# The order behind the last score tile written out by hand, with the first pair's last MLP moved into it, in a four-layer DiT-style block on one core

## The edit

Item 44's up projection, GELU and down projection leave slots 122 and 123 and run behind slot 127. Its norm and modulation stay in slot 121. The engine loops of TensorE and ScalarE end at slot 127, and what follows is a written list. In it the last pair's value product is split in two (`apply_last_probs8`): the part with slot 126's exponents comes first, in a pair of banks, and the part with slot 127's later. Pieces of item 44's up projection stand between these steps; items 45, 46 and 47 follow, each down projection behind the next item's up projection where there is one, and the split of item 45's up projection goes. The banks of the scores are opened to the list. VectorE and GpSimd keep their loops over virtual slots, with the new table of slots. As slot 122 has no GELU any more, slot 123 becomes a shared slot.

```diff
@@ -101,12 +101,10 @@
 
 
 
+TAIL = range(ITEMS - 4, ITEMS)
 TAIL_NORM = {ITEMS - 3: SLOTS - 2, ITEMS - 2: SLOTS + 2, ITEMS - 1: SLOTS + 5}
-TAIL_UP = {ITEMS - 3: SLOTS, ITEMS - 2: SLOTS + 3, ITEMS - 1: SLOTS + 5}
-TAIL_GELU = {ITEMS - 3: SLOTS + 2, ITEMS - 2: SLOTS + 4, ITEMS - 1: SLOTS + 5}
-TAIL_DOWN = {ITEMS - 3: SLOTS + 4, ITEMS - 2: SLOTS + 6, ITEMS - 1: SLOTS + 6}
-
-SPLIT = ITEMS - 3
+TAIL_UP = {ITEMS - 4: SLOTS + 1, ITEMS - 3: SLOTS + 3, ITEMS - 2: SLOTS + 4, ITEMS - 1: SLOTS + 5}
+TAIL_DOWN = {ITEMS - 4: SLOTS + 4, ITEMS - 3: SLOTS + 5, ITEMS - 2: SLOTS + 6, ITEMS - 1: SLOTS + 7}
 
 
 def mlp_slot(i):
@@ -196,7 +194,7 @@
 
 
 def gelus_at(n):
-    return [i for i in MLP_ITEMS if TAIL_GELU.get(i, up_slot(i)) == n]
+    return ups_at(n)
 
 
 def downs_at(n):
@@ -289,13 +287,13 @@
             for u in range(2):
                 place(("up", i, u), among=(at[u],))
         else:
-            for u in range(F if i in GLU_MLP else 1 if i == SPLIT else 2):
+            for u in range(F if i in GLU_MLP else 2):
                 place(("up", i, u))
         if n in QUAD:
             act += TABLES
 
     place(("mod", 0))
-    for n in range(START, END):
+    for n in range(START, SLOTS):
         if n - 2 in WIDE_NO:
             pe = max(pe, probs[n - 2])
             place(("heads", n - 2), 2)
@@ -339,8 +337,6 @@
             place(("ctx_norm", CTX_NORM_AT[n]))
         if n in CTX_PROJ_AT:
             place(("ctx_proj", CTX_PROJ_AT[n]))
-        if n >= SLOTS and pair_end(n - 3):
-            place(("o8", n - 3))
         for i in norms_at(n):
             place(("norm", i))
         for m in wide_qk_at(n):
@@ -356,7 +352,7 @@
                 place_up(n, i)
         for i in narrow_qk_at(n):
             place(("qk8", i))
-        if n < SLOTS and pair_end(n - 3):
+        if pair_end(n - 3):
             place(("o8", n - 3))
         for i, part in wide_v_at(n):
             place(("v", i, part))
@@ -365,11 +361,38 @@
         for i in results_at(n):
             if not among_narrow(i):
                 place(("out", i))
-        if up_slot(SPLIT) + 2 == n:
-            place(("up", SPLIT, 1), among=[r for r in range(BANKS) if r != places["up", SPLIT, 0][0][0]])
         for i in ups_at(n):
             if not among_narrow(i):
                 place_up(n, i)
+
+    pe = max(pe, dve)
+    place(("turned", LAST, 0))
+    place(("turned", LAST, 1))
+    probs[LAST] = act
+    for r in range(RING_AT):
+
+        there[r], free[r] = None, pe
+
+    place(("heads8", LAST), 2)
+    place(("o8", LAST - 2))
+    place(("up", TAIL[0], 0))
+    pe = max(pe, probs[LAST])
+    place(("up", TAIL[0], 1))
+    place(("o8", LAST))
+    place(("back8", LAST_ITEM))
+    place(("norm", TAIL[-2]))
+    place(("up", TAIL[1], 0))
+    place(("out", LAST_ITEM))
+    place(("up", TAIL[1], 1))
+    place(("out", TAIL[0]))
+    place(("norm", TAIL[3]))
+    for u in range(2):
+        place(("up", TAIL[2], u))
+    place(("out", TAIL[1]))
+    for u in range(2):
+        place(("up", TAIL[3], u))
+    place(("out", TAIL[2]))
+    place(("out", TAIL[3]))
     return places
 
 
@@ -965,14 +988,13 @@
                 nc.scalar.copy(v64[e % 2][:, b, 8 * half:8 * half + 8, 0:HALF],
                                ring(("v", i, part)).rearrange("p (h d) -> p h d", d=HALF)).then_inc(v64_ready, 1)
 
-            for n in range(START, END):
+            for n in range(START, SLOTS):
                 if n - 3 in ROPE_NO:
                     take_back(n - 3)
                 if n - 1 in QUAD:
                     exponents(n - 1, 0)
                 for i in back8_at(n):
-                    if i != LAST_ITEM:
-                        take_back8(i)
+                    take_back8(i)
                 if n in SHARED_NO:
                     shift_last(n)
                 if n - 1 in QUAD:
@@ -981,7 +1003,7 @@
                     take_back(n - 2)
                 for i in early_norms_at(n):
                     modulate(i)
-                if pair_end(n - 2) and n - 2 != LAST:
+                if pair_end(n - 2):
                     copy_heads8(n - 2)
                 if n == min(CTX_NORM_AT):
                     act.wait_ge(rest_loaded, 16)
@@ -1005,6 +1027,14 @@
                 for i in gelus_at(n):
                     if not among_narrow(i):
                         gelu(i)
+            for half in range(2):
+                exponents(LAST, half)
+            gelu(TAIL[0])
+            modulate(TAIL[-2])
+            gelu(TAIL[1])
+            gelu(TAIL[-2])
+            modulate(TAIL[-1])
+            gelu(TAIL[-1])
 
         @block.vector
         def _(dve):
@@ -1111,7 +1141,8 @@
 
                 dve.wait_ge(heads_ready, QUAD_NO[LAST] + 1)
                 dve.wait_ge(o8_turned, PAIR_NO[LAST] - 1)
-                nc.vector.tensor_copy(heads8[PAIR_NO[LAST] % 2][:], ring(("heads8", LAST))[:, 0:W]).then_inc(last_heads8_copied, 1)
+                nc.vector.tensor_copy(heads8[PAIR_NO[LAST] % 2][:].rearrange("p (b n) -> p b n", b=NB),
+                                      ring_pair(("heads8", LAST))[:, :, 0:P]).then_inc(last_heads8_copied, 1)
 
             def take_last_back8():
                 e = ATT_ITEM[LAST_ITEM]
@@ -1296,6 +1327,22 @@
                                       v64[e % 2][:, b, 4 * q + h, :], start=True, stop=True)
                 last.then_inc(heads_ready, 1)
 
+            def apply_last_probs8(v):
+
+                k, (i, q) = QUAD_NO[LAST], QUAD[LAST]
+                e = NARROW_ITEM[i]
+                if v == 0:
+                    await_place(("heads8", LAST))
+                    pe.wait_ge(v8_ready, e + 1)
+                dst = ring_pair(("heads8", LAST))
+                pe.wait_ge(probs_ready, 2 * (k - 1 + v) + 2)
+                cols = slice(9 - 9 * v, 9 - 9 * v + GROUP)
+                for b in range(NB):
+                    for r in range(4):
+                        last = mm(dst[GROUP * r:GROUP * r + GROUP, b, 0:P], v8[e % 2][:, b, 4 * r + q - 1 + v, cols],
+                                  probsT[PROBS_AT[LAST - 1 + v]][:, NB * r + b, :], start=(v == 0), stop=(v == 1))
+                last.then_inc(heads_ready, 1)
+
             def apply_probs8(n):
 
                 k, (i, q) = QUAD_NO[n], QUAD[n]
@@ -1520,8 +1567,6 @@
                     turn_ctx_norm(CTX_NORM_AT[n])
                 if n in CTX_PROJ_AT:
                     project_ctx(CTX_PROJ_AT[n])
-                if n >= SLOTS and pair_end(n - 3):
-                    turn_heads8(n - 3)
                 for i in norms_at(n):
                     turn_norm(i)
                     if i == 0:
@@ -1552,11 +1597,31 @@
                         project_out(i)
                     elif not among_narrow(i):
                         mlp_down(i)
-                if up_slot(SPLIT) + 2 == n:
-                    mlp_up(SPLIT, range(F // 2, F))
                 for i in ups_at(n):
                     if not among_narrow(i):
-                        mlp_up(i, range(F // 2 if i == SPLIT else F))
+                        mlp_up(i)
+
+            turn(LAST)
+            apply_last_probs8(0)
+            turn_heads8(LAST - 2)
+            mlp_up(TAIL[0], range(0, 1))
+            apply_last_probs8(1)
+            mlp_up(TAIL[0], range(1, 2))
+            turn_heads8(LAST)
+            mlp_up(TAIL[0], range(2, F))
+            turn_back8(LAST_ITEM)
+            turn_norm(TAIL[2])
+            mlp_up(TAIL[1], range(0, 1))
+            project_out(LAST_ITEM)
+            mlp_up(TAIL[1], range(1, F))
+            mlp_down(TAIL[0])
+            turn_norm(TAIL[3])
+            mlp_up(TAIL[2])
+            mlp_down(TAIL[1])
+            mlp_up(TAIL[3])
+            mlp_down(TAIL[2])
+            mlp_down(TAIL[3])
+
 
 
 def pack_weights(inputs):
```

## The computation

```python
sh_msa, sc_msa, sh_x, sc_x, sh_mlp, sc_mlp = jnp.split(silu(c) @ W_ada + b_ada, 6, axis=-1)
qkv = _modulate(_ln(x), sh_msa, sc_msa) @ W_qkv + b_qkv
x = x + (_attend(_heads(q), _heads(k), _heads(v)) @ W_proj + b_proj)
h2 = _modulate(_ln(x), sh_x, sc_x)
ctx = text_embed @ W_ctx + b_ctx
out = _attend(_heads(h2 @ W_q), _heads(ctx @ W_k), _heads(ctx @ W_v))   # 16 heads of 8
x = x + (out @ W_out + b_out)
h3 = _modulate(_ln(x), sh_mlp, sc_mlp)
hidden = gelu(h3 @ W_fc1 + b_fc1, approximate=True)                      # 128 -> 512
x = x + (hidden @ W_fc2 + b_fc2)
```

## Where the time went without the edit

| | us |
|---|---|
| median of 3 runs (lowest to highest) | 744.01 (743.51 to 745.97) |
| the profiled execution's own time | 743.58 |
| its span in the trace | 741.8 |
| TensorE matmul busy | 701.7 (95%) |
| VectorE busy | 507.4 (68%) |
| ScalarE busy | 438.5 (59%) |
| GpSimd busy | 372.8 (50%) |

### One profiled run, no edit

One profiled execution on the slowest core, in us unless ns is written; L12 is line 12 of the kernel. 1 busy time (PEld: TensorE's weight loads), 2 busy tenths in 40 slices (PEclk: granted clock), 3 DMA queues, 4 the chain that ended last, 5 costly groups with the idle time before them and its releaser, 6 DMA issues.

```text
span 741.8 us, 24635 instructions
## 1 busy us (share of the span) xinstructions
PE 701.7 (95%) x10258; PEld 579.0 (78%) x10258; DVE 507.4 (68%) x820; ACT 438.5 (59%) x972; POOL 372.8 (50%) x586
## 2 busy tenths in 40 slices
PE   8999989998999999999999999999999988999876
PEld 7777767777887887887888888888888877777665
DVE  4798867795788789767554546555545576888772
ACT  3667777746445445547485455546466556677854
POOL 5467647999999999888311301110102314434321
PEclk9999999999999999999999999999999999999999
DMA  8400300000000020000003000000000000000000
GB/s 319 189 3 2 116 3 2 2 2 2 2 2 2 3 111 6 3 2 3 2 2 115 2 1 3 3 2 2 2 2 1 2 2 2 3 2 4 2 10 22
DMA packets 5677, 17.75 MB, mean 24 GB/s; under 512 B 1472, under 2 KB 3776, under 8 KB 4800
## 3 DMA queue, kind: packets, MB, share of 16 engines
q1 hardware_dynamic: 5568, 16.18, 5.9%
HBM read 15.65 MB, written 0.52 MB: 22 GB/s over the span
## 4 chain that ended last, share of the span: by engine, by line
PE 73%; DVE 12%; ACT 5%; POOL 4%; issue 4%; DMA 1%; SPq 0%; POOLq 0%; ACTq 0%; DVEq 0%
PE ps L1479 9%; PE ps L1295 9%; PE ps L1413 8%; PE ps L1455 7%; PE ps L1414 6%; PE ps L1324 6%; DVE top L1080 6%; PE ps L1280 5%; PE ps L1261 5%; DVE shifted L1093 4%; PE ps L1347 4%; PE ps L1270 4%; PE ps L1360 4%; PE ps L1310 3%; PE ps L1436 2%
## 5 line engine op out<-in xcount | busy, mean ns | idle before, releaser
L861 ACT ACTIVATE probsT<-ps 128x512 f32<-128x512 f32 x216 | 122.4, 601 | 139.6 <-PE ps L1324 136.6
L1080 DVE TENSOR_REDUCE top<-ps 128x8 f32<-128x1024 f32 x128 | 156.3, 1221 | 30.5 <-PE ps L1261 19.3
L1093 DVE TENSOR_TENSOR shifted<-ps,top 128x1024 f32<-128x1024 f32 (+1 forms) x128 | 141.2, 1103 | 4.4
L690 POOL TENSOR_TENSOR var_eps<-mean_var,epsilon 128x2 f32<-128x2 f32 x47 | 9.7, 206 | 263.0 <-DVE mean_var L1022 263.0
L768 POOL TENSOR_TENSOR qk<-unrotated,small_sb 128x512 f32<-128x512 f32 x64 | 99.4, 1573 | 11.5 <-ACT unrotated L938 11.5
L884 ACT COPY oT<-ps 128x256 f32<-128x256 f32 x128 | 41.7, 383 | 91.5 <-PE ps L1436 91.5
L1324 PE MATMUL ps<-small_sb,shifted 64*128 64x64 f32 x2048 | 89.0, 226 | 3.2 <-DVE mod_sum L1052 1.1
L1295 PEld LDWEIGHTS ps<-v,probsT 128*64 128x64 f32 x2048 | 65.0, 137 | 32.8 <-issue 23.9
L1144 DVE TENSOR_TENSOR by_cos<-unrotated,small_sb 128x512 f32<-128x512 f32 x64 | 70.3, 1117 | 23.9 <-ACT unrotated L938 22.1
L1324 PEld LDWEIGHTS ps<-small_sb,shifted 64*128 64x128 f32 x2048 | 76.6, 139 | 12.5 <-issue 5.8
L774 POOL TENSOR_TENSOR qk<-by_cos,qk 128x512 f32<-128x512 f32 x64 | 84.6, 1341 | 0.0
(11 more groups left out here) (131 smaller groups left out, 1309.7 us busy)
## 6 DMA issues: line engine op xcount, KB each, us to landing
wide_w<-weights_dram SPq DMA_DIRECT2D x4, 2048.0 KB, 8.6
w_sb<-weights_dram SPq DMA_DIRECT2D x3, 512.0 KB, 12.0
wide_w<-mod_w_dram SPq DMA_DIRECT2D x1, 1408.0 KB, 11.2
small_sb<-small_dram SPq DMA_DIRECT2D x1, 1233.5 KB, 8.2
w_sb<-weights_dram SPq DMA_DIRECT2D x4, 256.0 KB, 11.6
w_sb<-weights_dram SPq DMA_DIRECT2D x1, 768.0 KB, 13.3
xs<-x_dram SPq DMA_DIRECT2D x4, 128.0 KB, 3.4
out_dram<-xs SPq DMA_DIRECT2D x4, 128.0 KB, 1.8
```

The costliest lines, as they stand in the source:

```text
L861: nc.scalar.activation(probsT[PROBS_AT[n]][:, :, HALF * half:HALF * half + HALF], ring(("turned", n, half)).rearrange("p (j n) -> p j n", ...
L1080: nc.vector.tensor_reduce(top[k % 2][:].rearrange("p (h b) -> p h b", h=banks), score_blocks(n), AX.X, ALU.max, negate=True).then_inc(top_ ...
L1093: nc.vector.tensor_tensor(shifted[k % 2][:, 0:some * each, :].rearrange("p (h b) m -> p h b m", b=each), score_blocks(n)[:, 0:some], top[k ...
```

## On the chip

Change in run time: -0.79%.

The changed kernel took 737.90 us as the median of six executions (736.91 to 738.82), the kernel before beside it 743.94 us: 0.9921 of its time, interval 0.9905 to 0.9937. The profiled execution took 738.82 us, with a span of 737.0 us.

A forecast was written before the change was run, and what follows sets the result against it. The prediction took the order of the slots to bound the kernel near item 44's MLP. Sum: 744.0 us, less 4.9 us in slots 121 to 124, plus 0.4 us behind slot 127, gives 739.5 us; range 738.4 to 741.6 us.

The forecast's parts named there:

- the win in the slots: Slots 121 to 124, without item 44's MLP, take about 9.9 us instead of 14.83; everything behind comes 4.9 us earlier.
- allowed for this in words: Slot 121 keeps item 44's modulation, so a few tenths less were allowed for slots 121 to 124.
- the time behind slot 127: From slot 127's turn to the end, about 19.8 us against 19.4 before, 0.4 us more.
- a row of matmuls: Behind slot 127, no long wait is left for TensorE; its matmuls take about 19.8 us.
- the split value product: Behind slot 127, the last pair's value product, split in two, ends about 0.4 us earlier.
- 4 us of idle time: TensorE idle for about 4 us behind slot 127 in the old order; item 44's matmuls fill these gaps.
- new matmuls: Item 44's up and down projections behind slot 127: 1.73 + 1.78 = 3.5 us, up to 3.9 us.
- the division, the copies and the table load with the GELU: Work behind slot 127 during which TensorE was said to be mostly idle in the old order, about 4 us.
- The other side: Tail grows by the full 3.9 us, slots 121 to 124 win little over 3 us; about 745 us, no separate chance given.

## Review

### Why the prediction was wrong

The prediction said 739.5 us, 738.4 to 741.6 us, and the kernel took 737.90 us, 0.5 us under the range. "Tail" is here the stretch from the turn of slot 127 to the last sum. Three terms make up the miss: the tail came out 0.9 us below what was forecast for it, the win in the slots 0.2 us smaller than forecast, and 0.7 to 0.8 us do not lie in the changed part.

**What the change did.** From slot 121's maximum to the end the kernel takes 43.6 and 43.5 us in two traces of the changed kernel, against 48.85 us before: 5.3 us. Of these, 4.7 us come from slots 121 to 124, which no longer carry an MLP (14.83 to 10.12 us), and 0.5 to 0.6 us from the tail (19.42 to 18.91 and 18.80 us), which takes that MLP in and is shorter all the same. With the MLP put back into the slots, they took 14.81 us again and the kernel 1.0003 of the time before: the move is the main cause.

**Right: the size and place of the win in the slots.** It was read from the same three slots of the pair before, 9.91 us. It came out at 4.7 us against 4.9. The 0.2 us is slot 122: item 44's modulation stays in slot 121, so ScalarE modulates two items there, the matmuls of the last pair's q and k wait 0.37 us for the second, and slot 123 starts 3.27 us behind slot 122 and not 3.06. The prediction had allowed for this in words, and left it out of the sum.

**What the 4.7 us were.** Slot 122 won 1.33 us (4.60 to 3.27), and none of it by the table load: with the GELU replaced by an Identity, hence without its table loads, it still took 4.59 us, as TensorE ran the up projection (1.99 us) ahead of slot 123's scores. Slot 123 won 3.38 us (7.16 to 3.78): 1.30 us with the table loads, by the same run (5.86 us), and the other 2.08 us go with the rest. The down projection's piece in the old chain (from 704.10 us) is 2.05 us long, which would account for them. In the Identity run TensorE never waits for more than 0.22 us from 701.21 us to slot 124's scores at 705.66 us, and the down projection stands in this row. But it was not taken out by itself, nor was the sharing of slot 123's subtraction with ScalarE, which came with the change (VectorE's part 1.22 to 0.96 us). Two table loads of 1.28 us went from the slots, and one of them had cost nothing.

**Wrong: the time behind slot 127.** This is the step that failed. The prediction put the tail 0.4 us longer, as a row of matmuls of about 19.8 us; it was 0.5 to 0.6 us shorter, 18.8 to 18.9 us. The picture of the row was near: in the changed kernel TensorE is busy for 17.78 of the 18 us from 716 to 734 us, its longest wait there is 0.22 us, and the split value product ends 0.43 us earlier. Its length was wrong, and it does not follow from the prediction's own terms: 19.39 us less 4 us of idle time plus 3.5 to 3.9 us of new matmuls are 18.9 to 19.3 us. The idle time itself was 4.40 us (TensorE busy for 14.99 of 19.39 us), which makes it 18.5 to 18.9. With a tail 0.5 us shorter the sum would have been 738.6 us. Also wrong was that the row alone sets the tail. A path of equal length runs beside it, from the output projection of item 43 through its sum, the statistics, GpSimd's power and VectorE's norm to the turn of item 47's norm (721.58 to 724.87 us, 3.3 us in which TensorE does other work), and 9.5 us of matmuls stand behind it. With item 44's MLP left out of the changed kernel the tail took 18.67 us, only 0.1 to 0.2 us less, and TensorE stood for 2.00 us ahead of that turn: in this order the moved work is nearly free, where a row of matmuls alone would have given 3.5 us back.

**Missed: why the old tail stood idle.** The prediction named the division, the copies and the table load with the GELU. The largest wait, 2.18 us ahead of the turn back of item 43 (the transpose of the last pair's attention result), was for a PSUM bank: the model of the order had given it the bank of item 45's up projection, free only behind a GELU with its table load. Opening the four banks of the scores in the kernel before, and nothing else, took 2.46 us out of the tail (19.42 to 16.96 us) and 0.38% off the time (0.9962, interval 0.9950 to 0.9974). In the changed kernel, closing them again made the tail 2.6 us longer (21.48 us, one execution). So the banks pay for the moved MLP: 16.96 us with banks alone, 18.8 to 18.9 us with the whole change, which leaves 1.9 us as the price of the MLP and the new order together. The written order without the MLP needs 18.67 us where the old order with open banks needs 16.96: by itself the new order is no gain, it is one into which the MLP fits. Item 44's MLP moved behind slot 127 in the old order with open banks was not run.

**Missed: the spread ahead of the change.** From 743.94 us the traced 5.3 us lead to 738.6 us, inside the range; the other 0.7 to 0.8 us do not show in the traced part. The changed kernel's times came in two groups on both chips, 736.9 to 737.3 and 738.6 to 739.6 us, and its median falls with the share of each. On the first chip there were three of each, so the median of 737.90 us lies in the gap between them: that the time fell out of the range was decided as much by this share, which is luck, as by the tail. On the second chip, with four of six in the upper group, it was 738.95 us beside 742.60, a difference of 3.7 us. Traces of eight executions, which share all code up to slot 121, reach it between 690.57 and 693.72 us. The granted clock falls in some of them and not in others. Against the trace with the least of it, the falls before 28 us cost 1.0 to 1.7 us and the one near 170 us about 1.5 us. The range had room for an error in the sum and none for this. That the lower group of the changed kernel is one without such a fall is likely, as its granted clock is 0.995 to 0.998 against 0.991 to 0.993 in the upper group, and was not traced.

**The other side** (the tail grows by the full 3.9 us because ScalarE's fixed order holds TensorE up) did not come: ScalarE's table load runs from 717.30 us, during the second half of the value product, and the GELUs of items 44 and 45 are done before their down projections are due.

### What to carry to other kernels

Before costing work moved into a gap, find what ends the gap: a wait that names ScalarE can be for a PSUM bank, and the list of banks tells which. In the kernel before, opening four idle banks was worth 2.46 us, about half of the 5.3 us of the whole change. Write the sum of a stretch out term by term, old length less idle time plus new work, and check that its parts add up: here they gave 0.5 to 0.9 us less than the forecast made of them. When a change is under one per cent, compare stretches of the trace that begin behind the common code, and give the range room for what the clock does ahead of them.

### What the runs showed of the hardware

TensorE's granted clock fell in the midst of a warm kernel, from 1.00 to 0.50 (2.4 to 1.2 GHz) for some microseconds, behind idle times of about 2 us, and not in every execution. Near 168 us TensorE waits 2.03 or 2.04 us for a norm of GpSimd in all eight traces. In the changed kernel the matmuls behind it are slow (granted clock 0.50 from 171 to 174 us); in the trace without item 44's MLP they are not (1.00):

```profile
170.41 0.41 PE L1435 MATMUL ps<-small_sb,normed 128*128 128x128 f32 x2 [2.04 <-POOL normed L731]
170.66 0.98 PE L1460 MATMUL ps<-hT,wide_w 128*128 128x256 f32 x2
171.43 1.06 PE L1461 MATMUL ps<-hT,wide_w 128*128 128x256 f32 x2
```

```profile
169.14 0.41 PE L1431 MATMUL ps<-small_sb,normed 128*128 128x128 f32 x2 [2.04 <-POOL normed L728]
169.38 0.66 PE L1456 MATMUL ps<-hT,wide_w 128*128 128x256 f32 x2
169.88 0.59 PE L1457 MATMUL ps<-hT,wide_w 128*128 128x256 f32 x2
```

The fall shifts what follows by about 1.5 us; six of the eight traces have it, with a granted clock of 0.91 from 160 to 180 us, and two have 1.00. Behind slot 127 the wait of 2.00 us in the kernel with the MLP put back and that of 2.18 us in the kernel with the Identity were followed by falls that cost 1.5 and 3.0 us, while the same waits in the trace of before (2.18 us) and in that without item 44's MLP (2.00 us) were not. In the changed kernel TensorE is busy for 17.78 of the 18 us from 716 to 734 us, and neither of its two traces shows a fall there. That filling the tail guards it is not shown, as how often the kernel before loses time that way was not measured. The Trainium skill, TensorE: Matmul & The Clock Gate, section "Part 1: The HAM clock gate", describes a clock at half rate after TensorE has been idle, and a slow start whose length differs from run to run of one kernel. The traces agree: the granted clock is 0.50 behind the idle times above, and near the start, from 12 to 20 us, it is 0.83 in one trace and 1.00 in another. They show such falls at 170 us and at the end as well.

A switch of ScalarE's table cost its 1.28 us and no more in these traces. In the kernel before, the exponents of slot 121 ended at 698.52 us, the load began at 698.54 us, and the GELU started at 699.84 us; where the switch was on the path its removal gave 1.30 us. The Trainium skill, ScalarE: Activation LUTs, section "What ACT_TABLE_LOAD costs", has about the same 1283 ns for the load, but adds a drain of about 1380 ns, some 2.66 us in all, for every switch to another set. No such drain shows here, and the measured 1.3 us decides.
